# Two value rounds of the wide attention blocks get new places in TensorE's program

## The diff under test

In the wide blocks round 4 moves from behind the next head's unit 0 to behind unit 10 of its own head, after that unit's first score, with a wait of its own for the exponentials up to unit 9. Round 5 moves from behind the next head's unit 1 to behind its unit 0, with a wait of its own for the exponential of unit 10. Behind unit 0 two of its three scores, not one, now stand ahead of the value round. The places of the narrow blocks stay, but what is left of a wide head is now placed by the kind of that head, not of the next.

```diff
-        def old_rounds(s, u):
+        def old_rounds(before, u):
+
+            if before.kind is MAIN:
+                return (ROUNDS - 1,) if u == 0 else ()
+            return (ROUNDS - 2, ROUNDS - 1) if u == 1 else ()
+
+        def rounds_at(s, u):
 
             if s.kind is MAIN:
-                return range(ROUNDS - 2 + u, ROUNDS - 1 + u) if u < 2 else ()
-            return range(ROUNDS - 2, ROUNDS) if u == 1 else ()
-
-        def rounds_at(s, u):
-
-            if s.kind is MAIN:
-                return range((u - 3) // 2, (u - 1) // 2) if u >= 3 and u % 2 else ()
+                return {3: (0,), 5: (1,), 7: (2,), 9: (3,), 10: (4,)}.get(u, ())
             return range((u - 5) // 2, (u - 1) // 2) if u in (5, 9) else ()
...
-                        for n, c in here[0:1]:
+                        early = 2 if u == 0 and s.kind is MAIN else 1
+                        for n, c in here[0:early]:
                             score(n, c, freed)
                         if before:
-                            for rnd in old_rounds(s, u):
+                            for rnd in old_rounds(before, u):
+                                if u == 0:
+                                    pe.wait_ge(exp_done[before.j], UNITS)
                                 values(before, rnd)
...
                         for rnd in rounds_at(s, u):
+                            if u == UNITS - 1:
+                                pe.wait_ge(exp_done[s.j], UNITS - 1)
                             values(s, rnd)
-                        for n, c in here[1:]:
+                        for n, c in here[early:]:
                             score(n, c, freed)
```

## What the kernel has to compute

```python
q = (x @ Wq.T).reshape(d, n, h)      # d = 128 heads, n = 2708 nodes, h = 8
k = (x @ Wk.T).reshape(d, n, h)
v = (x @ Wv.T).reshape(d, n, h)
a = jnp.einsum('dnh,dmh->dnm', q, k) * scale
a = a + spatial_encoding + edge_encoding      # both are adj here
a = jax.nn.softmax(a, axis=2)
out = jnp.einsum('dnm,dmh->dnh', a, v)
out = out.reshape(n, h * d)
return out @ Wo.T
```

## Where the time went without the edit

| | |
|---|---|
| median of 3 runs | 15069.62 us (15068.06 to 15079.09) |
| profiled execution, its own time | 15066.75 us |
| its span in the profile | 15065.0 us |
| PE (TensorE) busy | 13629.3 us, 90% |
| DVE (VectorE) busy | 12765.1 us, 85% |
| ACT (ScalarE) busy | 12307.6 us, 82% |
| mean granted TensorE clock | 0.973 |
| in a wide block, 5000 to 5500 us: PE, DVE, ACT busy | 468.27, 443.92, 444.52 us |

### One profiled run, no edit

The page is one execution under the profiler, slowest core; times in us unless marked ns, Lnnn a source line. Parts: engine busy times, 40 slices in busy tenths (PEclk is TensorE's granted clock), DMA queues, the critical chain, the costliest instruction groups (busy, mean ns, idle before and its releaser), DMA issues. The chain is left out here.

```text
span 15065.0 us, 289243 instructions
## 1 busy us (share of the span) xinstructions
PE 13629.3 (90%) x87962; PEld 5845.0 (39%) x87962; DVE 12765.1 (85%) x39829; ACT 12307.6 (82%) x14309; POOL 941.5 (6%) x4629
## 2 busy tenths in 40 slices
PE   5779999998999998999999899999989999899987
PEld 3323333333333333333333333333344444444445
DVE  3778888888888888888888788888878988888875
ACT  1468888888888888888888788888878888888871
POOL 0000000000000000000000000000000000000000
PEclk8989999999999999999999999999999999999997
DMA  6352333332222222222222222222233333333345
GB/s 241 107 141 60 63 61 60 63 61 81 57 56 58 56 56 82 56 58 56 56 58 56 81 57 56 58 56 56 58 80 75 75 74 79 80 75 73 75 99 172
DMA packets 1347747, 1137.92 MB, mean 76 GB/s; under 512 B 875197, under 2 KB 1180245, under 8 KB 1336806
## 3 DMA queue, kind: packets, MB, share of 16 engines
q1 hardware_dynamic: 1347638, 1136.60, 29.7%
HBM read 1011.68 MB, written 135.90 MB: 76 GB/s over the span
## 5 line engine op out<-in xcount | busy, mean ns | idle before, releaser
L1244 DVE CUSTOM_DVE_ANT_0 arena<-psP,arena 128x452 f32<-128x452 f32 (+3 forms) x16896 | 9977.5, 621 | 1455.1 <-PE psP L766 1332.2
L993 ACT ACTIVATE arena<-psS 128x1024 f32<-128x1024 f32 (+1 forms) x8448 | 7538.9, 916 | 878.6 <-PE psS L771 596.7
L771 PE MATMUL psS<-arena 75*128 75x512 bf16 (+1 forms) x16896 | 5291.9, 357 | 893.0 <-ACT psS L971 523.2
L766 PE MATMUL psP<-arena 72*128 72x452 bf16 (+1 forms) x16893 | 5403.5, 362 | 90.2 <-DVE part_max L1244 55.7
L971 ACT ACTIVATE psS<-arena 128x1024 f32<-128x1024 f32 (+1 forms) x4608 | 4271.3, 927 | 295.3 <-DMA arena<-adj_t 149.1
L803 PE MATMUL psO<-arena 128*32 128x512 f32 (+4 forms) x36864 | 4030.6, 525 | 0.8 <-ACT arena L993 0.8
L766 PEld LDWEIGHTS psP<-arena 72*128 72x128 bf16 (+1 forms) x16893 | 1703.0, 106 | 3939.4 <-DVE part_max L1244 2728.3
L1261 DVE TENSOR_TENSOR psS<-psS,arena 128x512 f32<-128x512 f32 (+1 forms) x3840 | 2424.5, 631 | 255.2 <-PE psS L771 254.8
L771 PEld LDWEIGHTS psS<-arena 75*128 75x128 bf16 x16896 | 1556.5, 99 | 2321.1 <-ACT psS L971 976.7
L793 PE MATMUL psS<-ident,arena 128*128 128x128 f32 (+1 forms) x14080 | 2122.6, 269 | 0.0
L793 PEld LDWEIGHTS psS<-ident,arena 128*128 128x128 f32 (+1 forms) x14080 | 1777.4, 141 | 441.5 <-issue 7.7
(11 more groups left out here) (113 smaller groups left out, 2786.4 us busy)
## 6 DMA issues: line engine op xcount, KB each, us to landing
arena<-k_parts SPq DMA_DIRECT2D x1536, 380.8 KB
arena<-in_adj SPq DMA_DIRECT2D x30, 2708.0 KB, 12.4
arena<-q_parts SPq DMA_DIRECT2D x3072, 24.0 KB
arena<-v_tiles SPq DMA_DIRECT2D x768, 88.0 KB, 3.0
arena<-in_adj SPq DMA_DIRECT2D x39, 1354.0 KB, 8.8
arena<-att_out SPq DMA_DIRECT2D x84, 576.0 KB, 7.4
att_out<-arena SPq DMA_DIRECT2D x2048, 18.0 KB
arena<-q_parts SPq DMA_DIRECT2D x1536, 15.5 KB
```

What stands on the lines that cost most here:

```text
L766: pe.matmul(psP[0:r, c % 3, 0:w], q_max[s.j][0:KQ, t * P:t * P + r], k_max[s.j][0:KQ, cc * CW:cc * CW + w], start=True, stop=True).then_in ...
L771: return pe.matmul(psS[:, pair(s.j, u) + x, 0:kind.w].rearrange("p (t n) -> p t n", t=kind.nt), k_exp[s.j][0:KQ + 3, c * P:(c + 1) * P], q ...
L993: act.activation(probs[:, u, :, 0:w], psS[:, slot:slot + 2, 0:w], ACT.Exp, scale=2.0)\
L1244: dve.tensor_tensor_reduce(junk[0:r, c % 3, 0:w], psP[0:r, c % 3, 0:w], adj_rows[0:r, t, cc * CW:cc * CW + w], 1.0, LOWEST, ALU.add, ALU.m ...
```

## A guess before measuring

No single engine was taken to set the pace in wide blocks; TensorE, VectorE and ScalarE form a ring that stands still at the head boundary. Saving 0.7 us per head, 512 x 0.7 = 358 us, gave 14,710 us, range 14,560 to 14,930.

## Timing with the edit

Run time went down by 2.6%.

With the change the kernel takes 14,687.65 us, the median of 4 runs (14,677.42 to 14,692.33), against 15,073.5 us (15,068.06 to 15,079.09) of the kernel before. The ratio is 0.9743, with a 95% interval of 0.9726 to 0.976: 386 us less, or 386/512 = 0.754 us for each head of a wide block. The profiled execution took 14,686.18 us; its span is 14,684.4 us.

The account below looks back on a forecast made before the run.

Parts of the forecast that it names:

- the first step: At a wide head's boundary TensorE idles 1.25 us, half for the seed of next unit 0, half for unit 1's exponential.
- The slower case: Round 4 ahead of unit 0 delays its exponential and last score 0.45 us per wide head: 230 us added, 15,300; slower 0.07.

## Afterwards

### Why the prediction was right, and where its account was wrong

The main cause, outright: in the kernel before, ScalarE's copy of the sums stood ahead of the exponential of unit 1 in ScalarE's program and waited 1.24 us in each wide head for the sixth value round, which TensorE issued only behind unit 1. (A head is worked through in 11 units of logits and exponentials, numbered from 0, and six value rounds.) That wait held the exponential back, and through it unit 3, which reuses its bank and for which TensorE idled 0.63 us. With the copy alone put behind that exponential, both value rounds where they were, the kernel went from 15,080.89 to 14,663.31 us, 418 us less; the whole change brings 386. In both kernels TensorE no longer waits for that exponential. The Trainium skill, TensorE: Matmul & The Clock Gate, under "Architectural detail: the array is 16× 32×32, not 1× 128×128", says "ACT/DVE are strict FIFO"; the trace agrees, as the exponential of unit 1 started at 6013.25, directly behind the copy (6012.76), though its addition had run from 6011.34 for 0.69 us.

- The forecast of 14,710 us was 22 us off, and the gain of 0.7 us per head was measured as 0.754. The path that was forecast (the sixth round ends earlier, the copy no longer waits, the exponential of unit 1 and unit 3 come earlier) is the one that the traces show. The 0.7 itself was chosen between 0.45 and 0.95 and not added up from rows, so that it came so near is in part luck.
- "The change removes no work" held: TensorE runs 87,962 matmuls before and after.
- Unit 0 was to come 0.45 us later, and unit 1 to keep its place. They came 0.33 us later and 0.10 us earlier, counted from the start of unit 10. The sixth round was to end more than a microsecond earlier; it ends 2.04 us earlier, ahead of unit 1, and the copy no longer waits.
- Unit 3 was to start up to 0.9 us earlier, less what VectorE takes back. It starts 1.08 us earlier at one boundary and 0.43 us at the next, 0.755 on average, which is the gain per head. The limit was put in VectorE's short idleness before unit 3's addition. VectorE is the limit, but by another way: at every second boundary it idles 0.64 us ahead of the first maximum that it takes of the next head's scores, its work behind that comes later, TensorE waits for it to free score banks, and unit 3 comes 0.65 us later than at the other boundaries.
- What did not hold is the share that the first step gave to TensorE's stall before unit 0, where it waits for ScalarE to write the seed of adjacency: the step put half of TensorE's idleness at the boundary there, and round 4 was to fill it. With the copy alone moved this stall stayed as it was (0.62 us per head in both kernels), and still all the gain came. Filling it is not needed as such.
- What round 4's move does is to make room. With round 5 moved alone, both rounds stood ahead of unit 1; the copy no longer waited, but the exponentials waited 1.67 us per head for logits and addition where it had been 0.67, and only 166 us came. With round 4 moved alone, the copy's wait fell from 1.28 to 0.54 us per head, and 258 us came. Both work on the start of one exponential, which needs the copy out of its way, its logits and its addition. The two gains add up to 424 us where the whole change has 386; each is known to some 25 us, so whether they overlap isn't shown.
- The narrow blocks stayed as they were, as forecast: from 12,000 to 14,000 us, all narrow heads, TensorE was busy 1862.92 us before and 1862.28 us after.
- The slower case, unit 0's delay not made up, didn't come about.

### What to carry to other kernels

Before moving work to fill a stall of the busiest engine, look for an instruction that waits at the head of another engine's program while ready work stands behind it; putting it behind that work can bring the same gain by itself. When a producer is moved ahead to end such a wait, check what it pushes back: the same consumer may then wait for that instead. Try each half of a two-part change alone: here one half by itself got 166 of 386 us, as it pushed back what the other half keeps in place.

### What the runs showed of the hardware that was not expected

After the change wide heads take 18.36 and 19.00 us in turn, where all took 19.44 before. In the slower ones VectorE idles ahead of its first maximum of the next head's scores. Its timeline in one head of each sort, after:

```profile
6005.54 0.62 DVE L1249 CUSTOM_DVE_ANT_0 arena<-psP,arena 128x452 f32<-128x452 f32 x1
...
6024.62 0.63 DVE L1249 CUSTOM_DVE_ANT_0 arena<-psP,arena 128x452 f32<-128x452 f32 x1 [0.64 <-PE psP L766]
...
6026.51 1.94 ACT L998 ACTIVATE arena<-psS 128x1024 f32<-128x1024 f32 x2 [0.29 <-DVE psS L1266]
```

The exponential of unit 1 then waits 0.29 us for the addition. One turn of the program's loop holds two heads, and the boundary with this idling is that between two turns (the copy at 6025.65 is the 268th, and turns start at even heads). VectorE idles there in every kernel that was measured. In the kernel before, its first maximum behind such a boundary:

```profile
6068.28 0.63 DVE L1244 CUSTOM_DVE_ANT_0 arena<-psP,arena 128x452 f32<-128x452 f32 x1 [0.67 <-PE psP L766]
```

With the copy alone moved, the first two maxima behind such a boundary, and behind the next one, inside a turn:

```profile
6014.31 0.63 DVE L1246 CUSTOM_DVE_ANT_0 arena<-psP,arena 128x452 f32<-128x452 f32 x1 [0.64 <-PE psP L766]
...
6015.17 0.63 DVE L1246 CUSTOM_DVE_ANT_0 arena<-psP,arena 128x452 f32<-128x452 f32 x1 [0.23 <-PE psP L766]
...
6032.52 0.63 DVE L1246 CUSTOM_DVE_ANT_0 arena<-psP,arena 128x452 f32<-128x452 f32 x1 [0.21 <-PE psP L766]
...
6033.81 0.63 DVE L1246 CUSTOM_DVE_ANT_0 arena<-psP,arena 128x452 f32<-128x452 f32 x1 [0.66 <-PE psP L766]
```

There the two maxima wait 0.87 us in both cases, and all heads take 18.62 to 18.65 us. After the change they wait for nothing inside a turn (6005.54 above), and the 0.64 us between turns stand out. So the idling belongs to the place between two turns of the loop and not to the change; what VectorE does in it the profile doesn't show.

TensorE's busy time isn't a measure of its work here. With the same matmuls in each head, it was 7418.03/406 = 18.27 us per head before, 7712.95/416 = 18.54 us with round 4 moved alone and 7657.67/423 = 18.10 us with the copy moved alone (2000 to 10000 us). Of the last two, round 4 alone leaves TensorE the less idleness (0.69 us per head against 0.81), and yet its kernel is 160 us slower. The Trainium skill, Perfetto Trace Analysis, under "Tensor Engine Instruction (MATMUL, LD_WEIGHTS)", says that the profiler estimates the end of TensorE's instructions; these figures fit that, but no run here shows it. ScalarE's idleness per head goes with the time where the times lie far apart: 2.42 us before, 2.01 with round 5 alone, 1.82 with round 4 alone, (8000 - 7017.54)/406 and so on. Among the three fastest kernels it doesn't: 1.65 us with the copy alone, 1.60 with one score ahead of round 5 and 1.57 with the whole change, for 14,663, 14,715 and 14,688 us.
